# Bunching the mask sums of a graph layer among its attention sums: runs of three pairs instead of single ones

**Profile.** The page is one execution under the profiler, slowest core; times in us unless marked ns, Lnnn a source line. Parts: engine busy times, 40 slices in busy tenths (PEclk is TensorE's granted clock), DMA queues, the critical chain, the costliest instruction groups (busy, mean ns, idle before and its releaser), DMA issues.

```text
span 667.3 us, 9039 instructions
## 1 busy us (share of the span) xinstructions
PE 645.6 (97%) x3016; PEld 435.7 (65%) x3016; DVE 517.0 (77%) x926; ACT 397.6 (60%) x603; POOL 378.7 (57%) x204
## 2 busy tenths in 40 slices
PE   4999979999999999999999999999999999999996
PEld 2433656667676666667667677667666676666785
DVE  5787999678786787768777699797965787666695
ACT  5566866655564646646656566564764665654663
POOL 4556455555575545635465457864576447544494
PEclk9999999999999999999999999999999999999999
DMA  8998836775587767866587455975687666776340
GB/s 321 403 395 304 321 109 221 223 232 194 188 285 253 232 189 241 301 202 216 193 291 259 162 190 185 342 241 165 212 274 277 202 203 233 254 233 200 118 157 32
DMA packets 45982, 154.36 MB, mean 231 GB/s; under 512 B 6256, under 2 KB 6896, under 8 KB 45936
## 3 DMA queue, kind: packets, MB, share of 16 engines
q1 hardware_dynamic: 23328, 82.20, 36.4%
q10 hardware_dynamic: 22608, 71.59, 31.6%
HBM read 149.56 MB, written 4.21 MB: 230 GB/s over the span
## 4 chain that ended last, share of the span: by engine, by line
PE 88%; DVE 4%; DMA 4%; issue 1%; POOL 1%; ACT 1%; DVEq 0%; ACTq 0%
PE attn_ps L806 17%; PE attn_ps L807 17%; PE attn_ps L808 17%; PE conv_ps L789 14%; PE conv_ps L790 14%; DMA xin<-in_x 3%; PE post_ps L832 2%; PE post_ps L834 2%; PE post_ps L833 2%; DVE junk L594 1%; PE post_ps L876 1%; PE attn_ps L789 1%; PE attn_ps L790 1%; DMA wst<-in_wsat 1%; DVE stats L581 1%
## 5 line engine op out<-in xcount | busy, mean ns | idle before, releaser
L381 POOL TENSOR_TENSOR esum<-esum,g_all 128x1024 f32<-128x1024 f32 x120 | 295.0, 2458 | 239.5 <-DVE g_lo L637 238.3
L637 DVE TENSOR_TENSOR g_lo<-g_all,g_hi 128x1024 fp32r<-128x1024 f32 x128 | 200.0, 1563 | 76.7 <-ACT g_hi L462 76.3
L462 ACT ACTIVATE g_hi<-g_all 128x1024 fp32r<-128x1024 f32 x128 | 135.1, 1055 | 173.1 <-PE attn_ps L808 163.4
L806 PE MATMUL attn_ps<-g_hi,x_hi 128*128 128x512 f32 x508 | 209.5, 412 | 1.9 <-DVE s_lo L645 1.5
L807 PE MATMUL attn_ps<-g_hi,x_lo 128*128 128x512 f32 x508 | 198.9, 391 | 0.0
L808 PE MATMUL attn_ps<-g_lo,x_hi 128*128 128x512 f32 x508 | 198.6, 391 | 0.0
L627 DVE SCALAR_TENSOR_TENSOR g_all<-e_ps,cap,raw 128x512 f32<-128x512 f32 x256 | 178.9, 739 | 15.6 <-ACT e_ps L455 14.7
L455 ACT ACTIVATE e_ps<-lbc,nr 128x512 f32<-128x512 f32 x256 | 166.2, 678 | 25.8 <-DVE g_all L627 17.3
L789 PE MATMUL conv_ps<-raw,xh 128*128 128x512 bf16 x424 | 165.7, 391 | 0.0
L790 PE MATMUL conv_ps<-raw,xl 128*128 128x512 bf16 x424 | 164.3, 388 | 0.0
L806 PEld LDWEIGHTS attn_ps<-g_hi,x_hi 128*128 128x128 f32 x508 | 95.7, 188 | 25.9 <-issue 1.9
(11 more groups left out here) (92 smaller groups left out, 509.9 us busy)
## 6 DMA issues: line engine op xcount, KB each, us to landing
raw<-in_adjt ACTq DMA_DIRECT2D x125, 512.0 KB, 3.4
raw<-in_adjt SPq DMA_DIRECT2D x120, 512.0 KB, 4.4
raw_more<-in_adjt SPq DMA_DIRECT2D x11, 512.0 KB, 8.7
xres<-in_x SPq DMA_DIRECT2D x8, 512.0 KB, 7.0
xin<-in_x ACTq DMA_DIRECT2D x14, 256.0 KB, 6.6
xg<-in_x SPq DMA_DIRECT2D x7, 512.0 KB, 5.9
out<-xres SPq DMA_DIRECT2D x7, 512.0 KB, 3.0
lbc<-l_scratch ACTq DMA_DIRECT2D x8, 256.0 KB, 5.6
```

The costliest lines, as they stand in the source:

```text
L381: pool.tensor_tensor(s, s, src, ALU.add).then_inc(esum_done, 1)
L462: act.activation(g_hi[:, p % RH, :, :], g_all[:, p % RG, :, :], ACT.Copy).then_inc(ghi_done, 1)
L637: dve.tensor_tensor(g_lo[:, p % RH, :, :], g_all[:, p % RG, :, :], g_hi[:, p % RH, :, :].bitcast(F32), ALU.subtract).then_inc(glo_done, 1)
L806: pe.matmul(attn_ps[:, f, :], x_hi[:, j, cols], hi, start=(j == 0), stop=False)
```

**Timings so far.**

| what | value |
|---|---|
| time, median of 3 runs | 668.67 us (667.27 to 669.74) |
| the profiled execution | 669.23 us, its span 667.3 us |
| granted TensorE clock, mean | 0.993 |
| TensorE matmul busy | 645.6 us (97%) |
| VectorE busy | 517.0 us (77%) |
| ScalarE busy | 397.6 us (60%) |
| GpSimd busy | 378.7 us (57%) |
| DMA, mean | 231 GB/s |

**Computes.**

```python
h0 = relu(layernorm(x))
type_sum = adj @ h0                                  # mask sum, feeds two gates
attn_a = sigmoid(concat([type_sum, h0], 1) @ Wa.T + ba)
attn_b = sigmoid(concat([type_sum, h0], 1) @ Wb.T + bb)
h = h0 @ W_sa
scores = (h @ a_sa[0, :256])[:, None] + (h @ a_sa[0, 256:])[None, :]
e = where(adj != 0, exp(-leaky_relu(scores, 0.01)), 0)
x_a = (e / (sum(e, 1) + 1e-5)) @ h
x_b = adj @ (h0 @ W_gcnb) + b_gcnb                   # the mask sum again
out = x + sigmoid(attn_a * x_a + attn_b * x_b)
```

**Change tried.** The place of each mask sum is still worked out from `ENDS`, but not for one pair at a time: the 16 pairs of a group stand in six runs of 3, 3, 3, 3, 2 and 2, each run behind one pair of `attn`. For groups 2 to 7 the places were these before (16 runs of one pair each): 6 to 10, 12 to 16, 18 to 23 for group 2; every pair from 26 to 41 for group 3; 43 to 58 for group 4; 61, 62, 63, 65, 67, 68, 70, 71, 73, 74, 76, 77, 79, 80, 82, 83 for group 5; 85 to 100 for group 6; 102 to 117 for group 7. They are now:

| group | runs of 3, 3, 3, 3, 2, 2 behind the `attn` pairs |
|---|---|
| 2 | 8, 12, 15, 19, 21, 23 |
| 3 | 28, 31, 34, 37, 39, 41 |
| 4 | 45, 47, 51, 54, 56, 58 |
| 5 | 63, 68, 73, 77, 79, 83 |
| 6 | 87, 90, 93, 95, 98, 100 |
| 7 | 104, 107, 110, 111, 115, 117 |

The pairs at which a group of `attn` ends (15, 31 and so on) are still followed by a mask sum. The number of matmuls, their shapes, the loads and the buffers are the same; the load of each mask is issued in the same order among the mask loads.

```diff
+import itertools
...
+    TOGETHER = [3, 3, 3, 3, 2, 2]
...
     for g in range(2, NG):
         lo, hi = ENDS[g - 1], ENDS[g]
-        spots = [lo + 1 - (-(i + 1) * (hi - lo - 1) // PG) for i in range(PG)]
+
+        spots = [lo + 1 - (-q * (hi - lo - 1) // PG) for q in itertools.accumulate(TOGETHER)]
         for b in range(lo + 1, hi):
             if b % PG == PG - 1 and b not in spots:
-                spots[spots.index(b + 1)] = b
-        for q, b in enumerate(spots):
-            AFTER[b].append((g, q))
+                spots[min(i for i, c in enumerate(spots) if c > b)] = b
+        qs = iter(range(PG))
+        for b, n in zip(spots, TOGETHER):
+            AFTER[b] += [(g, q) for q in itertools.islice(qs, n)]
```

**Forecast.** TensorE was taken to bound the kernel where the change acts. Fewer runs of mask sums gave -2.1 us and supply stalls +1.5 us, so -0.6 us: 668 us, with a range of 664.5 to 673 us.

**Outcome.** New time over old: 0.998, so close to no change.

| | before | after |
|---|---|---|
| time, median of 12 runs each | 668.87 us (667.27 to 670.07) | 667.47 us (666.76 to 668.19) |
| ratio | | 0.998, 95% interval 0.997 to 0.9989 |
| span of the profiled execution | 667.3 us | 665.0 us |

What follows compares the result with a forecast made beforehand.

Steps and rivals of the forecast that it cites:

- That TensorE bounds the stage, and that only its own cost can give time: Second half of the kernel: TensorE is the bound, so gain comes only from what changing between kinds of sums costs it.
- the one wait of 1.5 us at a group's end: TensorE's wait for a finished sum, before a weight product placed as before; expected to stay at 1.5 us.
- A run costs about 0.04 us, put into the sum as 0.035, so 60 fewer give 2.1 us: Groups 2 to 7: a run of mask sums costs TensorE about 0.04 us beyond its matmuls; 96 become 36, saving 2.1 us.
- That stalls give 1.5 us of it back: Bunched pairs over g outrun the making of g, chiefly in group 5; the sum counts 1.5 us lost.
- the stock of three finished pairs: Buffers of g when a run of mask sums ends: three waiting pairs cover runs of three, not group 5's fives.
- a second five: Group 5: two of three five-pair stretches were said to have VectorE's extra dot products, with stalls of 1 to 2 us each.
- the stalls had been estimated at about 2 us a line earlier: Supply stalls of g over the whole kernel: about 2 us in all, though the sum used 1.5 us.
- Without the stalls: The forecast's case with no supply stalls of g: 666.5 us.
- the forecast's slow case: VectorE falls behind where dots meet long runs over g, 1.5 us in each of six groups: 675 us; slower side 0.27.

**Why the prediction came out near, and which step was off.**

**The main cause.** The mask sums work on 16-bit operands and the sums over g on 32-bit ones, and each run of mask sums among sums over g cost TensorE 0.040 us beyond its matmuls. Bunching made 36 runs out of 96, worth 60 x 0.040 = 2.4 us in the trace. Some 0.85 us of it came back, nearly all as two new waits for PSUM banks, which leaves 1.55 us in the trace. The median fell by 1.4 us, from 668.87 to 667.47 us (ratio 0.998, 0.997 to 0.9989). Two kinds of runs show the cause. With the mask sums cut into 89 more runs the kernel took 2.9 us more. With mask sums of 32-bit operands in the single places (the masks left out, so that the layer is not computed) it took 3.3 us less than before, and bunching them then saved nothing (666.52 us against 665.69 us).

**That TensorE bounds the stage, and that only its own cost can give time: right.** In the middle of the trace it works without a pause, but for the two new waits told below; the one wait of 1.5 us at a group's end, which was said to stay, is there with 1.5 us again.

**A run costs about 0.04 us, put into the sum as 0.035, so 60 fewer give 2.1 us: right, a little small.** It had been read from a single stretch. Over 50 places it is 0.040 us.

**That stalls give 1.5 us of it back: the step that was off.** They were to come from the supply of g: the stock of three finished pairs was said to cover runs of three pairs over g but not the five in a row of group 5, two times beside VectorE's dot products, where TensorE takes a pair every 2.7 us and VectorE makes one every 4.7 us. The place was the right one: the last of one such five, pair 73, is the tightest of the trace. But its g was ready 0.74 us before TensorE took it, and no pair behind the start waited for g. The stock had been mis-sized: the first pair of the five had 7.6 us in hand, and at a loss of about 1.9 us for each pair this covers four. The fifth was in time because the dot products stood beside only four of the five pairs; beside a second five, which was said to have them too, there were none. What the new order did cost, about 0.85 us, is another thing: two weight products, at 106 and 470 us, waited for VectorE to read out their PSUM bank, as no mask sum stands ahead of them any more. They cost 0.45 and 0.33 us.

**The sum.** Forecast were -2.1 + 1.5 = -0.6 us and 668.0 us, though the stalls had been estimated at about 2 us a line earlier; it came to about -2.4 + 0.85 = -1.55 us in the trace, and 667.47 us in the median. That the forecast lies within 0.6 us of this is partly luck: stalls that never came stood in the sum where waits that nobody foresaw came instead. Without the stalls the same sum gave 666.5 us, 1.0 us too low. In the forecast's slow case, six stalls of 1.5 us on top of the saving give 675.6 us rather than 675; none of them came.

**What stays open.** The run with 32-bit mask sums changed the weights, the streamed operand, its layout (the masks are read as every second 16-bit value) and its data at once, so which of them makes the change of kind cost time is not told apart. The cost goes with a gap that the profile shows ahead of the first weight load of each run (0.26 us on average, 96 times before, 36 after, 186 in the kernel with cut mask sums, none with 32-bit operands); most of that gap is hidden behind matmuls, since only 0.040 us reach the next pair. The 89 added runs cost less than that, 0.033 us each by the medians: beside a weight product one added mostly 0.01 to 0.03 us, elsewhere 0.040; why it is less there is open. The Trainium skill, in "TensorE: Matmul & The Clock Gate", section "Weight-path perf modes — Fast Weight Load (FWL) and DoubleRow", says that the faster weight load is taken for 128 weights that are not FP32. The trace agrees that the two kinds are loaded differently: 96 ns for the 16-bit weights, 188 ns for the 32-bit ones. That this difference is the cause is not shown.

**What to carry to other kernels.**

Where TensorE has no pauses left, look at the seams: compare the step across a change of operand kind with the step inside, over many places, and count the seams. Here each run was worth 0.040 us, so 60 fewer, less the new waits, moved the time by only 0.2%. Before a supply stall is put into a sum, read the time in hand from the trace (when each buffer was written, when it was taken) and wear it down pair by pair, at the pace of each pair; the pace alone overstated the stall here. Work that is moved away also leaves a gap behind: see which releases it used to cover. And when two traces differ, look at where they differ: 1.0 us of the 2.3 us between these two spans lay where nothing had been changed, where the granted clock was 0.50 for 3.4 us in one of them.

**What was not expected of the hardware.**

A change between 16-bit and 32-bit matmuls and back cost 0.040 us, while the matmuls themselves hardly differ: with 512 columns the step is 0.2258 us for the 16-bit kind and 0.2267 us for the 32-bit kind. A change to another sum, other weights and another PSUM bank within the 32-bit kind cost nothing that the steps show: 20, 28 and 36 matmuls with such a change took 4.533, 6.347 and 8.160 us, 0.2267 us each.
